# One image after another without a loop, and one convolution unit moved behind the last projection

**Profiler page.** One profiled execution on the slowest core, in us unless ns is written; L12 is line 12 of the kernel. 1 busy time (PEld: TensorE's weight loads), 2 busy tenths in 40 slices (PEclk: granted clock), 3 DMA queues, 4 the chain that ended last, 5 costly groups with the idle time before them and its releaser, 6 DMA issues.

```text
span 1881.2 us, 25825 instructions
## 1 busy us (share of the span) xinstructions
PE 1766.8 (94%) x8712; PEld 1313.5 (70%) x8712; DVE 1422.1 (76%) x2027; ACT 1030.7 (55%) x1551; POOL 193.7 (10%) x89
## 2 busy tenths in 40 slices
PE   2988999999999999999999999999999999998877
PEld 1763778667786688767777577866777667775655
DVE  5643877877878687787787788787787867766998
ACT  1648555665547655475555655466554865547222
POOL 1000001101001101110101110110111010011111
PEclk9999999999999999999999999999999999999998
DMA  7556334554446443463444634455443633234111
GB/s 275 161 158 223 112 113 157 173 175 124 146 135 218 130 140 119 146 227 110 143 142 132 234 113 131 138 189 170 123 146 126 211 101 101 79 113 138 63 53 81
DMA packets 65076, 271.31 MB, mean 144 GB/s; under 512 B 7344, under 2 KB 8624, under 8 KB 55728
## 3 DMA queue, kind: packets, MB, share of 16 engines
q1 hardware_dynamic: 63360, 268.46, 43.6%
q10 hardware_dynamic: 1584, 1.05, 0.2%
HBM read 202.38 MB, written 67.11 MB: 143 GB/s over the span
## 4 chain that ended last, share of the span: by engine, by line
PE 82%; DVE 7%; issue 6%; ACT 2%; DMA 1%; POOL 1%; SPq 0%; DVEq 0%; ACTq 0%; POOLq 0%
PE conv_ps L422 12%; PE conv_ps L423 12%; PE conv_ps L424 12%; PE gram_ps L492 12%; PE wide_ps L460 11%; PE wide_ps L521 10%; PE wide_ps L472 6%; PE wide_ps L479 5%; DMA x_img<-in_x 1%; ACT wide_ps L611 1%; DVE win_lo L801 1%; DVE weighted L786 0%; DVE stage L843 0%; DVE stage L840 0%; DVE points L796 0%
## 5 line engine op out<-in xcount | busy, mean ns | idle before, releaser
L422 PE MATMUL conv_ps<-win_hi,wc_hi 128*128 128x512 f32 x1152 | 520.1, 452 | 28.0 <-DVE far_sum L813 12.0
L423 PE MATMUL conv_ps<-win_lo,wc_hi 128*128 128x512 f32 x1152 | 462.0, 401 | 0.0
L424 PE MATMUL conv_ps<-win_hi,wc_lo 128*128 128x512 f32 x1152 | 460.8, 400 | 0.0
L592 ACT ACTIVATE xt<-wide_ps 128x512 f32<-128x512 f32 x256 | 153.0, 598 | 456.2 <-PE wide_ps L472 456.1
L942 POOL TENSOR_TENSOR diffs<-x_img 128x1024 f32<-128x1024 f32 x64 | 171.5, 2680 | 1428.7 <-DVE points L792 774.2
L620 ACT ACTIVATE win_hi<-points,rstd 128x1024 fp32r<-128x1024 f32 x192 | 220.3, 1152 | 140.9 <-DVE points L796 54.4
L801 DVE SCALAR_TENSOR_TENSOR win_lo<-points,rstd,win_hi 128x1024 fp32r<-128x1024 f32 x192 | 257.7, 1346 | 48.6 <-ACT win_hi L620 48.6
L422 PEld LDWEIGHTS conv_ps<-win_hi,wc_hi 128*128 128x128 f32 x1152 | 219.2, 190 | 95.1 <-issue 49.2
L492 PEld LDWEIGHTS gram_ps<-xt,et 128*128 128x128 f32 x2048 | 248.0, 191 | 22.3 <-DVE gram L741 5.5
L492 PE MATMUL gram_ps<-xt,et 128*128 128x129 f32 x2048 | 255.1, 275 | 8.2 <-DVE gram L741 4.3
L423 PEld LDWEIGHTS conv_ps<-win_lo,wc_hi 128*128 128x128 f32 x1152 | 220.0, 191 | 59.7 <-issue 21.8
(11 more groups left out here) (102 smaller groups left out, 1736.5 us busy)
## 6 DMA issues: line engine op xcount, KB each, us to landing
x_ring<-in_x SPq DMA_DIRECT2D x256, 512.0 KB, 3.8
out<-stage SPq DMA_DIRECT2D x64, 1024.0 KB, 4.8
x_pair<-in_x SPq DMA_DIRECT2D x112, 512.0 KB, 3.7
x_img<-in_x SPq DMA_DIRECT2D x8, 1024.0 KB, 12.7
stage<-in_w_top ACTq DMA_DIRECT2D x1, 192.0 KB, 21.6
stage<-in_w_middle ACTq DMA_DIRECT2D x1, 192.0 KB, 22.9
stage<-in_w_bottom ACTq DMA_DIRECT2D x1, 192.0 KB, 24.1
ident<-in_identity ACTq DMA_DIRECT2D x1, 64.0 KB, 5.2
```

What stands on the lines that cost most here:

```text
L422: pe.matmul(ps_out, w_hi, m_hi, start=start, stop=False)
L423: pe.matmul(ps_out, w_hi, m_lo, start=False, stop=False)
L424: return pe.matmul(ps_out, w_lo, m_hi, start=False, stop=stop)
```

**Timings so far.**

| what | value |
|---|---|
| median of 3 runs | 1886.48 us (1883.69 to 1887.23) |
| the profiled execution | 1882.98 us, its span 1881.2 us |
| TensorE busy, matmul | 1766.8 us, 94% |
| VectorE busy | 1422.1 us, 76% |
| ScalarE busy | 1030.7 us, 55% |
| GpSimd busy | 193.7 us, 10% |
| granted TensorE clock, mean | 0.987 |
| TensorE on the chain that ended last | 82% |
| GpSimd subtraction `diffs` (L942), one | 2680 ns |
| instruction transfers (queues q8 and q14) | 1.80 MB in 132 packets, for 25825 instructions |

**Computes.**

```python
# x: (8, 128, 128, 128) float32
def linear_attention(x, w_qkv, w_out, b_out):      # 4 heads of 32
    q, k, v = split(einsum('bchw,oc->bohw', x, w_qkv))
    k = softmax(k, axis=-1)                        # over the 16384 pixels
    context = einsum('bhdn,bhen->bhde', k, v)
    out = einsum('bhde,bhdn->bhen', context, q)
    return einsum('bchw,oc->bohw', out, w_out) + b_out

x = x + linear_attention(group_norm(x), w_qkv, w_out, b_out)
x = x + conv3x3(group_norm(x), weight)             # 128 -> 128 channels, padding 1
```

**Patch.** The loop over steps 1 to 6 goes, and every engine's stream has all nine steps one after the other. In `step_events`, the units that stand one behind each projection now end one projection earlier (the projection of block 13 has none behind it), and the unit that this leaves over stands behind the projection of block 15, ahead of the next image's first key product. The last unit stays behind that key product.

```diff
--- before.py
+++ after.py
@@ -169,13 +169,14 @@
                 out.append(("take_x1", g))
                 if g == 2:
                     beside("project2")
-                elif g < BLOCKS - 2:
+                elif g < BLOCKS - 3:
                     work(1)
             out.append(("load", BLOCKS + g + RING))
             statistics(1 if 3 <= g < 3 + HALVES - BLOCKS - BLOCKS // 2 else 0)
             if following:
                 out += {11: [("moments",)], 12: [("mean",), ("deviation",)], 13: [("variance",), ("eps",)],
                         14: [("scale_key",)]}.get(g, [])
+        work(1)
         out += [("key", 1, 0)] if following else []
         work(1)
         out += [("max", 1, 0)] if following else []
@@ -358,12 +359,10 @@
-        def image_steps(engine, step):
-            step(0, False, True, True)
-            with engine.Fori(1, IMAGES - 1) as q:
-                step(q, True, True, True)
-            step(IMAGES - 1, True, True, False)
-            step(IMAGES, True, False, False)
+        def image_steps(step):
+
+            for q in range(IMAGES + 1):
+                step(q, q > 0, q < IMAGES, q < IMAGES - 1)
```

More of the change, by code:

```diff
@@ L412, in step @@
                                      stage[:, t % 2].rearrange("c t r w -> c (t r w)")).then_inc(stage_free[t % 2], 16)
-            for q in range(IMAGES + 1):
-                step(q, q > 0, q < IMAGES, q < IMAGES - 1)
+            image_steps(step)
             for n in range(2):
@@ L557, in _ @@
             key(0, 0)
-            image_steps(pe, step)
+            image_steps(step)
         @block.scalar
@@ L654, in _ @@
             exp_block(0, 0)
-            image_steps(act, step)
+            image_steps(step)
         @block.vector
@@ L921, in _ @@
             running_max(0, 0)
-            image_steps(dve, step)
+            image_steps(step)
         @block.gpsimd
@@ L960, in _ @@
             pool.tensor_tensor(rstd[:, :], var_eps[:, :], minus_half[:, :], ALU.pow).then_inc(rstd_ready, 1)
-            image_steps(pool, step)
+            image_steps(step)
 _ORDER = ["x", "w_key", "w_value", "w_query", "w_out", "b_out", "w_top", "w_middle", "w_bottom", "identity", "group_mean", "head_mask"]
```

**Estimate beforehand.** TensorE, busy for 94% of the span, was taken to bound the kernel. 1886.5 - 12.5 for the jumps, nothing for the unit, gave 1874.0; a little for constants made it 1873.5 us, 8 times in 10 between 1867 and 1879.

**Effect.** New time over old: 0.9942, so faster.

The kernel after takes 1875.10 us (median of 4 runs, 1873.21 to 1878.19) against 1886.86 us before in the same comparison (1883.69 to 1887.83). The ratio is 0.9942 with a 95% interval of [0.9922, 0.9962]: 11.8 us or 0.6% faster. The forecast was 1873.5 us.

What follows compares the result with a forecast made beforehand.

Steps and rivals of the forecast that it cites:

- TensorE stops at each jump and the whole stop isn't won: At five jumps back, TensorE stops about 3.2 us before the next image's transposes; ScalarE's and VectorE's waiting work limits the gain.
- 2.50 us for each jump: Closing product to third block's transposes: 20.63 us inside the loop, 18.13 us at its exit; 12.5 us for five jumps.
- Moving the unit is worth nothing: Around the last projections: fills the key's 0.68 us wait, but the key still starts near 621.5; put at nothing.
- 0.8 us of new waiting between the last two projections: Block 15's projection, directly behind block 14's, waits for block 13's square, ending at 617.41; TensorE free at about 616.6.
- Code isn't a new cost: Instruction fetch: 1.80 MB for 25825 instructions, about 70 bytes each executed, so the loop's body seems fetched again per image.
- Constants instead of registers may give a little more: In the written-out steps, waits on constants instead of registers may give a little more, taking 1874.0 to 1873.5 us.
- The way to the other side: Running maximum behind moved unit's point sums and GpSimd's subtraction: 2.68 and 1.22 us at six images, 23.4 us, about 1897.

**Why the prediction was right.**

The main cause of the 11.8 us is the jump back that the loop makes on TensorE and on VectorE between two images, five times. With the engines written out and the unit left in its old place the kernel took 1875.26 us against 1885.35 us before, a ratio of 0.9943 [0.9922, 0.9964], the same as with the whole change (0.9942). With the loop kept and only the unit moved it took 1885.39 us, a ratio of 0.9999 [0.9987, 1.0012].

- **TensorE stops at each jump and the whole stop isn't won.** Right. TensorE stood still for 3.05 to 3.27 us at each of the five jumps (15.8 us in the kernel before); the five steps became 9.7 us shorter when only the loop went. Where the clock held, a stop of 3.05 us made the passage only 1.4 us longer: from the product that closes a step to the last Gram product of the next image it took 147.6 us, against 146.2 written out. In the loop TensorE stood still there for 3.05 us at the jump and for 1.04 us for VectorE's Gram sum. In the straight passage it waits 2.24 us (0.70, 0.36 and 1.18) for ScalarE and VectorE, so part of these waits lay under the stop.
- **2.50 us for each jump, read from the place where the loop is left.** The mechanism was right, the size too large. The forecast took the time from the product that closes a step to the third block's transposes, 20.63 us with a jump and 18.13 us where the loop is left. The straight passage was an exact sample: after the change the same stretch takes 18.13 us, to the hundredth. The passage with a jump was not: it was one of five, and the costliest. Measured by the last Gram product, the five jumps cost 2.2, 2.4, 1.4, 1.5 and 2.1 us, 9.6 us in all and 1.9 us on average. The difference between them goes with TensorE's clock: after three of the stops the granted clock fell, to a mean of 0.61 to 0.66 over the next 12 products, and these took 4.1 to 4.4 us; after the two cheap ones it stayed at 1.00 and they took 2.6 to 2.7 us. In the kernel with only the unit moved it fell after all five, twice for the whole stretch (a mean of 0.50, 5.20 us), and those passages lost 3.0 and 3.6 us. The stop before a fall was between 2.85 and 3.44 us long, the stop without one between 2.93 and 3.07 us; what decides wasn't found. The Trainium skill's page "TensorE: Matmul & The Clock Gate", Part 1, says that the array runs at half rate after at least one idle window, and these stretches agree, but only for some of the stops. All this is read from single traces. Over all runs, the kernel with only the loop gone is 10.1 us faster, 2.0 us for each jump; 25 runs of the kernel before spread from 1882.45 to 1889.04 us, and the longer ones mostly have a lower mean granted clock (0.981 to 0.988), so the number of falls may differ from run to run, which isn't shown.
- **Moving the unit is worth nothing.** Nearly right. Written out, it shortens the way from the product over the next image's moments to the one that closes the step by 0.2 us for each image (12.45 to 12.24 us), about 1 us in all, which the times don't show. The forecast had 0.8 us of new waiting between the last two projections, against 0.68 us of waiting in front of the next image's key product that the unit fills; the new wait came to 0.46 us. So the forecast's 1873.5 us lies as near to 1875.10 us as it does partly by luck: the jumps were priced about 2.4 to 2.9 us too high, and the unit, put at nothing, gave about 1 us back.
- **Code isn't a new cost.** Right: written out, the program doesn't fetch more, as the forecast had argued from the loop's body being fetched again for each image. Instruction transfers fell, from 132 packets and 1.80 MB to 115 packets and 1.53 MB. One of the two queues went from 87 to 72 packets in exactly those kernels in which TensorE is written out, and stayed at 87 where it keeps the loop: 15 packets, three for each jump, of about 17 KB ((1.43 - 1.18) MB / 15). The Trainium skill's page "Runtime: NRT & Kernel Launch", section "Instruction fetch mechanics", says that a taken branch out of the fetched window makes the engine wait until the target page has been fetched; the 15 packets and the five stops agree with it.
- **Constants instead of registers may give a little more.** Not seen, and the forecast's last 0.5 us with it. From the second block's Gram product to the last block's it took 132.0 us inside the loop (after the jump at 848.6 us) and 132.1 us written out.
- **The way to the other side, a running maximum held up by the moved unit's point sums and by GpSimd's subtraction.** It didn't happen. In the passage read after the change the subtraction ended at 617.5 us and the point sums that need it started at 621.3 us, behind another sum of VectorE. The maximum, which follows them, starts 1.86 us before the product that closes the step, against 1.94 us in the kernel before.

What the forecast didn't see, because it was hidden behind TensorE's stop: VectorE stops as well. With TensorE alone written out the kernel took 1880.69 us (0.9975 [0.9965, 0.9985]), not 1875: VectorE stood still for 1.1 to 1.4 us at each jump (6.2 us in five), TensorE's first convolution unit waited for it, and five steps stayed 6.1 us longer than with all engines written out, of the 9.7 us that the loop costs them. With TensorE alone in the loop nothing was won (1886.15 us, 1.0003 [0.9991, 1.0015]). With both written out and the loop kept on ScalarE and GpSimd the kernel took 1874.18 us (0.9937 [0.9921, 0.9954]), the whole gain. The forecast priced both stops without knowing, since the straight sample it used had neither. That the stop is a fetch of code at the jump is argued from the packets and not shown; that it goes with the jump is shown.

**What to carry to other kernels.**

In this kernel the loop around the images cost at its jump and not in its body. Elsewhere, look for idle time by issue in front of the loop's first instruction on the engine that bounds, and price it against a place where the same passage runs straight (the loop's exit), over all jumps and with the granted clock beside each. Writing out the bounding engine alone may win less than half (here 4.7 of 10.1 us), since a second engine's stop can be hidden behind the first; write out every engine whose first instructions in the body stand on the path, and leave the loop where no stop is seen. After that the next limit is in the same passage, here 2.2 us of waits for evictions and sums at every image.

**What was not expected of the hardware.**

The jump costs the engines unequally: TensorE 2.9 to 3.4 us, VectorE 1.1 to 1.4 us, ScalarE nothing that shows (its first eviction came 0.81 us after the closing product, with the loop and without).

The small scaling of the next key's weights on VectorE went from 0.29 us to 2.36 us in each of the six images with the moved unit, because GpSimd's subtraction now starts beside it. GpSimd's and VectorE's timelines of the kernel after:

```profile
615.16 2.35 POOL L940 TENSOR_TENSOR diffs<-x_img 128x1024 f32<-128x1024 f32 x1
...
615.22 2.36 DVE L724 TENSOR_SCALAR wk_now<-wk_raw,rstd 128x128 f32<-128x128 f32 x1 [0.67 <-POOL rstd L955]
```

It ends when the subtraction ends, and the same kernel's two scalings without a subtraction beside them took 0.29 us. It cost nothing here, since TensorE takes these weights only at 620.5 us. The Trainium skill's "GPSIMD Engine Reference", section 8, says that GpSimd shares its memory interfaces with VectorE and that they contend for some of VectorE's instructions; the two rows agree.

On a tighter path it does count, and this kernel has one. In its last step, which only convolves, the sum that makes a low window takes 3.39 to 3.43 us instead of 1.28 us at six places, each time when it starts 0.3 us behind a subtraction, before the change as after it. (Where a window started 0.28 us ahead of a subtraction, the window took 1.28 us and the subtraction 3.22 us instead of 2.35.) VectorE then has no idle time up to the sums that TensorE waits for:

```profile
1756.64 2.70 POOL L940 TENSOR_TENSOR diffs<-x_img 128x1024 f32<-128x1024 f32 x1 [13.77 <-ACT near_sb L649]
...
1756.98 3.43 DVE L799 SCALAR_TENSOR_TENSOR win_lo<-points,rstd,win_hi 128x1024 fp32r<-128x1024 f32 x1
...
1762.96 0.48 PE L420 MATMUL conv_ps<-win_hi,wc_hi 128*128 128x512 f32 x1 [2.43 <-DVE stage L820]
```

TensorE's six waits for these sums come to 8.2 us in the kernel after; what a subtraction at another place would win there wasn't tried.
